# Windowed attention on 8 cores: Q and K from quarter-array products, input loads issued at three places, V read in two halves

**Trace summary.** One profiled execution on the slowest core, in us unless ns is written; L12 is line 12 of the kernel. 1 busy time (PEld: TensorE's weight loads), 2 busy tenths in 40 slices (PEclk: granted clock), 3 DMA queues, 4 the chain that ended last, 5 costly groups with the idle time before them and its releaser, 6 DMA issues. The chain is left out here.

```text
span 1157.7 us, 54295 instructions; the slowest of 8 cores (1133.1 to 1157.7 us)
## 1 busy us (share of the span) xinstructions
PE 1050.5 (91%) x21790; PEld 882.0 (76%) x21790; DVE 932.7 (81%) x2891; ACT 867.9 (75%) x1726; POOL 850.2 (73%) x1163
## 2 busy tenths in 40 slices
PE   7989999999989998999999999899999998999886
PEld 7767877777777777878777777777787877778775
DVE  5867888889878888988888988888798888888612
ACT  4867887787777787878778778888777887878630
POOL 4758778877867877886777787787688777778522
PEclk8989999999999999999999999999999999999977
DMA  3566777778777777776777777776777776776752
GB/s 78 134 175 179 187 196 204 199 197 217 188 195 194 196 200 201 199 200 185 212 188 204 204 203 197 194 203 185 200 212 187 203 208 182 202 201 180 179 144 85
DMA packets 278508, 216.95 MB, mean 187 GB/s; under 512 B 107506, under 2 KB 242162, under 8 KB 278260
## 3 DMA queue, kind: packets, MB, share of 16 engines
q1 hardware_dynamic: 193012, 192.25, 61.8%
q10 hardware_dynamic: 85248, 21.24, 8.4%
HBM read 93.07 MB, written 82.58 MB: 152 GB/s over the span
## 5 line engine op out<-in xcount | busy, mean ns | idle before, releaser
L442 ACT ACTIVATE kmask<-ps 32x360 f32<-32x360 f32 x512 | 236.3, 461 | 16.7 <-PE ps L710 12.2
L354 POOL TENSOR_TENSOR wgt<-prob,total 128x144 f32<-128x144 f32 x512 | 239.0, 499 | 10.6 <-DVE total L617 10.4
L773 PE MATMUL ps<-turned,vd 128*32 128x72 f32 x8192 | 200.6, 237 | 44.5 <-DMA turned<-flat 41.0
L773 PEld LDWEIGHTS ps<-turned,vd 128*32 128x32 f32 x8192 | 162.6, 148 | 70.2 <-DMA turned<-flat 49.3
L710 PE MATMUL ps<-xn,wqk_s 128*128 128x360 f32 x512 | 178.4, 471 | 18.6 <-ACT vnat L432 18.0
L328 POOL TENSOR_TENSOR gn_rstd<-gn_var,minus_half 128x4 f32<-128x4 f32 x128 | 129.6, 1012 | 68.9 <-DVE gn_var L585 59.0
L364 POOL TENSOR_TENSOR hid_sq<-hid 128x324 f32<-128x324 f32 x64 | 46.5, 726 | 176.3 <-ACT hid L472 176.3
L759 PE MATMUL ps<-cst,wgt 128*128 128x128 f32 x1024 | 170.0, 289 | 1.1 <-issue 0.6
L448 ACT ACTIVATE prob<-prob 128x576 f32<-128x576 f32 x128 | 87.9, 687 | 108.2 <-POOL xres L386 55.4
L421 ACT ACTIVATE qbd<-ps,cst 128x480 f32<-128x480 f32 x256 | 159.1, 676 | 3.3
L368 POOL TENSOR_TENSOR ln_rstd<-ln_var,minus_half 108x12 f32<-108x12 f32 x64 | 145.3, 2271 | 17.4 <-DVE ln_var L636 16.9
(11 more groups left out here) (52 smaller groups left out, 1886.9 us busy)
## 6 DMA issues: line engine op xcount, KB each, us to landing
turned<-flat SPq DMA_DIRECT2D x512, 72.0 KB, 3.7
o_scr<-att SPq DMA_DIRECT2D x128, 288.0 KB, 4.8
canvas<-o_scr SPq DMA_DIRECT2D x64, 576.0 KB, 5.4
vd<-v_scr SPq DMA_DIRECT2D x512, 64.0 KB, 2.6
v_scr<-vnat SPq DMA_DIRECT2D x64, 360.0 KB, 3.9
xin<-in_x ACTq DMA_DIRECT2D x192, 108.0 KB
out_y<-xres SPq DMA_DIRECT2D x64, 324.0 KB
cst<-in_consts SPq DMA_DIRECT2D x1, 131.0 KB, 3.5
```

Source lines behind the costliest of these rows:

```text
L354: ins = nc.gpsimd.tensor_tensor(view(wgt[j], 0, P, w * PAIRS * P + hh * KEYS + 2 * w, (BLOCK, 16), (5, 3), (1, 3)), view(prob[j], 0, P, hh ...
L442: ins = nc.scalar.activation(kmask[j][n * 32:n * 32 + 32, n * QCOLS:(n + 1) * QCOLS], ps[n * 32:n * 32 + 32, KB:KB + QCOLS], ACT.Copy)
L773: ins = nc.tensor.matmul(view(ps, 64 * e + 32 * hp, 32, OB + a * 4 * NT, (16 * NT, 2), (1, 4 * NT)), view(vd[s % VRING], 0, P, at, (VREST, ...
```

**Starting point.**

| what | value |
| --- | --- |
| time, median of 3 runs | 1150.66 us (1150.42 to 1152.93) |
| the profiled execution: its time | 1159.54 us |
| the profiled execution: span of its slowest core | 1157.7 us |
| PE (TensorE matmul) busy | 1050.5 us (91%) |
| PEld (weight load) busy | 882.0 us (76%) |
| DVE (VectorE) busy | 932.7 us (81%) |
| ACT (ScalarE) busy | 867.9 us (75%) |
| POOL (GpSimd) busy | 850.2 us (73%) |
| Q and K products, L710, 128*128, 512 instructions | 178.4 us busy |
| copy of K, L442 / of Q, L421 | 236.3 / 159.1 us busy |
| mean granted TensorE clock, eight cores | 0.978 to 0.992 |

**Reference program.**

```python
def _L0_conv_ref(x, w_qkv, pos_embedding, w1, b1, ln_g, ln_b, w2, b2):
    qkv = jnp.einsum('bhwc,oc->bhwo', x, w_qkv)
    win = qkv[:, ri[:, None, :, None], ri[None, :, None, :], :]
    win = win.reshape(b, GRID * GRID, WS * WS, 3 * INNER)
    q, k, v = jnp.split(win, 3, axis=-1)
    q, k, v = (to_heads(q), to_heads(k), to_heads(v))
    attn = jnp.einsum('bhwid,bhwjd->bhwij', q, k) * HEAD_DIM ** (-0.5) + bias
    attn = jax.nn.softmax(attn, axis=-1)
    out = jnp.einsum('bhwij,bhwjd->bhwid', attn, v)
    ...
    canvas = canvas.at[:, ri[:, None, :, None], ri[None, :, None, :], :].add(tmp)
    h1 = jnp.einsum('bhwc,oc->bhwo', canvas, w1) + b1
    ...
    return jnp.einsum('bhwc,oc->bhwo', h1, w2) + b2

x = x + _L0_conv_ref(_gn(x), ...)
```

**Modification.**

- Q and K: the weight is stored once per copy (128 x 128 for both, in place of 128 x 256), and each product becomes two, of 64 input rows and 64 output rows: copy e of the images uses rows 64e to 64e + 63 and writes output half n ^ e, so that the four products of a half-step stand on the four quarters of the array. K's halves come out exchanged, and the copy of K reads them with `(n ^ 2)`.
- The three input loads of a step are issued at three places of ScalarE's order: before the first exponential, after the first copy of Q, and where all three stood.
- The eight reads of V on SyncE's queue become four, then the output's read and the first placing, then four.

```diff
--- before.py
+++ after.py
@@ -101,7 +101,7 @@
 
         ident = sb("ident", P)
         minus_half = sb("minus_half", PARTS * 4)
-        wqk_s = sb("wqk_s", 2 * P)
+        wqk_s = sb("wqk_s", P)
         wv_s = sb("wv_s", P)
         cst = sb("cst", consts.shape[1])
         blocks = cst[:, 0:4]
@@ -232,21 +232,21 @@
                 sp.dma_start(bass.AP(v_scr[q], 0, [[VPX, GP], [GP * VPX, 2], [1, VPX]]),
                              view(vnat[q], 0, GP, 0, (VPX, 2), (1, VPX))).then_inc(v_put[q], 16)
 
-            def get_v(s):
+            def get_v(s, kk):
                 q = s % 2
 
-                after(sp, av_done[3], s - VRING + 1)
-                sp.wait_ge(v_put[q], landed(s))
-                if s == 0:
-                    sp.wait_ge(v_pad, 32)
-                    sp.wait_ge(v_zero, VRING)
-                for kk in range(2):
-                    for g in range(2):
-                        for hh in range(2):
-                            src = bass.AP(v_scr[q], (kk * GP + g * (GP // 2)) * VPX + hh * VRUN,
-                                          [[VPX, KEYS], [10 * VPX, 4], [1, VRUN]])
-                            sp.dma_start(view(vd[s % VRING], (kk * 2 + g) * BLOCK + hh * KEYS, KEYS, hh * VRUN,
-                                              (VPX, 4), (1, VRUN)), src).then_inc(v_in[s % VRING], 16)
+                if kk == 0:
+                    after(sp, av_done[3], s - VRING + 1)
+                    sp.wait_ge(v_put[q], landed(s))
+                    if s == 0:
+                        sp.wait_ge(v_pad, 32)
+                        sp.wait_ge(v_zero, VRING)
+                for g in range(2):
+                    for hh in range(2):
+                        src = bass.AP(v_scr[q], (kk * GP + g * (GP // 2)) * VPX + hh * VRUN,
+                                      [[VPX, KEYS], [10 * VPX, 4], [1, VRUN]])
+                        sp.dma_start(view(vd[s % VRING], (kk * 2 + g) * BLOCK + hh * KEYS, KEYS, hh * VRUN,
+                                          (VPX, 4), (1, VRUN)), src).then_inc(v_in[s % VRING], 16)
 
             def place_w(s, j):
 
@@ -277,11 +277,13 @@
                 if runs(t - LAG_PUT):
                     put_o(t - LAG_PUT)
                 if runs(t - LAG_SCORE):
-                    get_v(t - LAG_SCORE)
+                    get_v(t - LAG_SCORE, 0)
                 if runs(t - LAG_PUT):
                     get_o(t - LAG_PUT)
                 if runs(t - LAG_TURN):
                     place_w(t - LAG_TURN, 0)
+                if runs(t - LAG_SCORE):
+                    get_v(t - LAG_SCORE, 1)
                 if runs(t - LAG_PROJ):
                     put_v(t - LAG_PROJ)
                 if runs(t - LAG_TURN):
@@ -440,7 +442,7 @@
                 after(act, scored[j], s)
                 for n in range(4):
                     ins = nc.scalar.activation(kmask[j][n * 32:n * 32 + 32, n * QCOLS:(n + 1) * QCOLS],
-                                               ps[n * 32:n * 32 + 32, KB:KB + QCOLS], ACT.Copy)
+                                               ps[(n ^ 2) * 32:(n ^ 2) * 32 + 32, KB:KB + QCOLS], ACT.Copy)
                 ins.then_inc(k_copied[j], 1)
 
             def exponential(s, j):
@@ -471,12 +473,12 @@
                 after(act, hid_squared, s)
                 nc.scalar.activation(hid[:, :], ps[:, HB:HB + HCOLS], ACT.Identity, bias=b1_mid[:, :]).then_inc(hid_copied, 1)
 
-            def load_x(s):
+            def load_x(s, n):
                 slot = s % XRING
 
-                after(act, biased, s - XRING + 1)
-                for n in range(XPARTS):
-                    nc.scalar.dma_start(view(xin[slot], 0, XROWS, n * 4 * C, (C, 4), (1, C)), x_v[s][n]).then_inc(x_in[slot], 16)
+                if n == 0:
+                    after(act, biased, s - XRING + 1)
+                nc.scalar.dma_start(view(xin[slot], 0, XROWS, n * 4 * C, (C, 4), (1, C)), x_v[s][n]).then_inc(x_in[slot], 16)
 
             def gelu(s):
                 q = s % 2
@@ -506,11 +508,15 @@
                     copy_av(t - LAG_TURN - 1, 1)
                 if runs(t - LAG_TURN):
                     copy_w(t - LAG_TURN, 1)
+                if runs(t + 2):
+                    load_x(t + 2, 0)
                 if runs(t - LAG_SCORE):
                     exponential(t - LAG_SCORE, 0)
                 if runs(t - LAG_PROJ):
                     copy_k(t - LAG_PROJ, 0)
                     copy_q(t - LAG_PROJ, 0)
+                if runs(t + 2):
+                    load_x(t + 2, 1)
                 if runs(t - LAG_TURN - 1):
                     copy_av(t - LAG_TURN - 1, 2)
                 if runs(t - LAG_TURN):
@@ -522,7 +528,7 @@
                 if runs(t - LAG_TURN):
                     copy_w(t - LAG_TURN, 3)
                 if runs(t + 2):
-                    load_x(t + 2)
+                    load_x(t + 2, 2)
                 if runs(t - LAG_SCORE):
                     exponential(t - LAG_SCORE, 1)
                 if runs(t - LAG_PROJ):
@@ -530,8 +536,9 @@
                     copy_q(t - LAG_PROJ, 1)
 
 
-            load_x(0)
-            load_x(1)
+            for s in range(2):
+                for n in range(XPARTS):
+                    load_x(s, n)
             act.wait_ge(halves_ready, 2)
             for j in range(2):
                 nc.scalar.activation(turned[j][:, :], view(nought, 0, P, 0, (0, BLOCKS * 2 * TCOLS)), ACT.Copy).then_inc(turned_zero, 1)
@@ -707,8 +714,10 @@
                 after(pe, q_copied[1 - j], s + j)
                 pe.wait_ge(v_copied[j], s + 1)
                 for n, to in ((1, KB), (0, QB)):
-                    ins = nc.tensor.matmul(ps[:, to:to + QCOLS], wqk_s[:, n * P:(n + 1) * P],
-                                           xn[s % 2][:, j * QCOLS:(j + 1) * QCOLS], start=True, stop=True)
+                    for e in range(2):
+                        half = n ^ e
+                        ins = nc.tensor.matmul(ps[64 * half:64 * half + 64, to:to + QCOLS], wqk_s[64 * e:64 * e + 64, n * C:(n + 1) * C],
+                                               xn[s % 2][64 * e:64 * e + 64, j * QCOLS:(j + 1) * QCOLS], start=True, stop=True)
                 ins.then_inc(qk_done[j], 1)
 
             def project_v(s, j):
@@ -880,10 +889,10 @@
     w = np.asarray(L0_conv_w_qkv).reshape(3, HEADS, HD, C)
 
 
-    wqk, wv = np.zeros((2, C, 2, 2, 2, 2, HD), f32), np.zeros((2, C, 2, HD, 2, 2), f32)
+    wqk, wv = np.zeros((2, C, 2, 2, 2, HD), f32), np.zeros((2, C, 2, HD, 2, 2), f32)
     for e in range(2):
         for n in range(2):
-            wqk[e, :, n, e] = w[n].reshape(2, 2, HD, C).transpose(3, 1, 0, 2)
+            wqk[e, :, n] = w[n].reshape(2, 2, HD, C).transpose(3, 1, 0, 2)
         wv[e, :, :, :, :, e] = w[2].reshape(2, 2, HD, C).transpose(3, 1, 2, 0)
 
 
@@ -917,7 +926,7 @@
 
     arrays = {
         "x": np.ascontiguousarray(x),
-        "wqk": wqk.reshape(P, 2 * P),
+        "wqk": wqk.reshape(P, P),
         "wv": wv.reshape(P, P),
         "bias_tab": bias_tab.reshape(P, 15),
         "w1_rows": np.ascontiguousarray(np.concatenate([w1, w1], axis=0)),
```

**Forecast.** The prediction took TensorE to bound the steady stretch, with ScalarE close behind. Of 73 us saved on TensorE it counted 45, plus 8 for the transfers, 53 together: 1150.7 - 53 = 1098 us, range 1055 to 1147.

**After the run.** The kernel now needs 1.5% less time.

The changed kernel took 1132.84 us (median of 4 runs, 1130.15 to 1136.16), the kernel before 1150.54 us beside it; the ratio is 0.985 with a 95% interval of 0.981 to 0.989. That is 17.7 us faster, a third of the 53 us that were forecast.

What follows compares the result with a forecast made beforehand.

Steps and rivals of the forecast that it cites:

- the 53 us that were forecast: Whole kernel: 45 us from TensorE's products plus 8 us for the transfers, from 1150.7 to 1098 us.
- the right sign: Whole kernel: faster given 0.83, same 0.04, slower 0.13.
- 45 of them from TensorE's products: End time: 45 us of TensorE's 73 us saving reach it, since ScalarE's in-order work soon binds.
- 8 from the transfers: Input loads and V's reads: split holds, earlier K copy for j = 1 and first placing issued sooner give 8 us.
- four quarters work together: Q and K products: eight quarter instructions overlap like the scores, about 3.4 at once, taking 0.81 us instead of 1.38.
- the two quarters of one product exclude each other: Q and K products: one shared PSUM bank forces three turns, 2.07 us, adding 88 us, near 1235 us; chance 0.1.
- 73 us of TensorE time: Q and K products on TensorE: 0.57 us less per half-step, over 128 half-steps.
- the prediction's first: Steady stretch: TensorE bounds the kernel, working with few gaps that end on ScalarE or on the placing transfers.
- the loads' holds: ScalarE's queue: three loads hold it 2.60 us in one piece; split, each hold falls where ScalarE often waits anyway.
- ScalarE did not become the limit: ScalarE: close behind TensorE at 974 of 1157.7 us, its in-order work soon binds once TensorE is faster.

**Why the prediction was wrong in size.**

The prediction had the right sign and counted 53 us, 45 of them from TensorE's products and 8 from the transfers. The measured 17.7 us (1150.5 to 1132.8) come from the transfers, none from the products: with the two moves of transfers alone the kernel took 0.983 of the time before, with both parts 0.985, and with the quarter products alone 1.010, that is 10 us more than the 1154.5 us measured beside it.

The main cause is the length of an iteration, from one start of GpSimd's bias addition to the next. In the kernel before, about every second iteration took about 17 us and the others 16.45; the moves bring the long ones down to 16.45 us, a length that TensorE does not set (point 3 below), so that faster products find little to shorten. On core 1, 23 of 52 iterations were under 16.6 us before, 45 with the moves alone and 40 with both parts. So the right sign was in part luck: it came from the term that had been counted at 8 us, not from the one of 45.

**That four quarters work together was right.** The prediction took the overlap from the scores (64 instructions in 1.09 us) and said 0.81 us for the product pair; it took 0.84 in place of 1.38. The rival that the two quarters of one product exclude each other because they write one PSUM bank would have shown 2.07 us, and falls. The Trainium skill, "TensorEngine Tiling (Array Packing)", Gotcha 1, says that different row tiles cannot access one bank at the same time; the two halves of K do write one bank, at different partitions, and the 0.84 us shows no turns, so here the measurement decides.

**The 73 us of TensorE time was mis-sized: it is 27.** The sum took the product's own stretch, 0.57 us over 128 half-steps, and left its neighbours out. From one start to the next the product fell only by 0.446 us (1.212 to 0.766), since the output behind the full-array product had already started before that product's 1.38 us were over; the transposes ahead of it take 0.09 us longer, the output behind it 0.14. That leaves 0.21 us. With the output set ahead of the quarters the transposes were back at 0.493 us from 0.587, and the variance, now behind the quarters, took 0.662 in place of 0.574: the price is paid at the border between work on the full array and work on quarters. Part of it can be seen in the weight loads: idle time ahead of the output's loads went from 4.0 to 69.0 us on core 1. The Trainium skill, "TensorEngine Tiling (Array Packing)", Key Properties, says that a change of the tiling mode drains TensorE; these rows agree with that, without a run that isolates the drain.

**That 45 us of it reach the end was wrong: nothing does.** The step that failed is the prediction's first, that TensorE bounds the kernel because it works with few gaps (the page before has it busy for 91% of the span). Points 1 and 2 say where TensorE's saved time went, point 3 what kept the iterations from becoming shorter:

1. TensorE waits for the placing of the attention weights, which SyncE issues in order behind V's reads and the output's read. Reaching that point earlier, it waits longer. Core 1 of the kernel with the moves alone:

```profile
PE ps L780 <- DMA turned<-flat: 37.2, 36, 3.5
```

and with quarters as well:

```profile
PE ps L782 <- DMA turned<-flat: 54.4, 41, 5.7
```

That is 17 of the 27 us on this core; as a mean of the eight cores the wait rises from 36.4 to 45.6 us, by 9.

2. Behind some of its long waits TensorE's granted clock falls from 2.4 to 1.2 GHz. TensorE's timeline of the changed kernel on core 1:

```profile
473.40 0.44 PE L819 MATMUL ps<-ident,ln_wide 108*128 108x108 f32 x3
475.70 0.78 PE L782 MATMUL ps<-turned,vd 128*32 128x72 f32 x32 [1.85 <-DMA turned<-flat]
476.41 0.79 PE L768 MATMUL ps<-cst,wgt 128*128 128x128 f32 x4
477.13 1.82 PE L751 MATMUL ps<-kmask,qbd 128*30 128x60 f32 x64
```

Busy time of each engine in three stretches of the same core (the stretch, its length, then PE, PEld, DVE, ACT, POOL, the granted clock as a share of full speed, the DMA share and GB/s):

```profile
471.00:475.00 4.00, 2.85 (x49) 1.76 (x42) 3.84 (x16) 3.68 (x8) 3.95 (x6) 1.00 0.94 230
475.00:478.00 3.00, 2.30 (x72) 1.92 (x76) 2.96 (x7) 2.58 (x6) 2.81 (x5) 0.80 0.76 222
478.00:482.00 4.00, 4.00 (x80) 3.67 (x76) 3.73 (x12) 2.83 (x5) 1.19 (x3) 0.72 0.88 211
```

Behind a wait of 1.85 us the scores take 1.82 us instead of 1.09. Not every long wait is followed by this: behind one of 2.32 us that ended at 440.82 us on the same core the granted clock was 1.00 from us 441 to 450. Between us 100 and 1060, as a mean of the eight cores, TensorE spent 23.9 us at 1.2 GHz with quarters and moves, 11.1 with the moves alone, 33.7 with quarters alone and 10.7 before. The 13 us more at half clock lose the work of six: with the 9 above this is an estimate of about 15 of the 27 us.

3. Where the placings come in time, another chain sets the pace. With half of V's reads left out, the kernel took 1118.3 us (0.969) with quarters and 1120.6 us (0.971) on the full array, and in both 49 of 52 iterations on core 1 were under 16.6 us, at about 16.45. With the moves alone, so without any quarter product, 45 of 52 stood there already (43 to 49 on the eight cores, against 23 to 27 in the kernel before). GpSimd's additions on core 1, in the kernel before:

```profile
635.54 1.81 POOL L386 TENSOR_TENSOR xres<-xin,b_row 108x768 f32<-108x768 f32 x1
652.01 1.84 POOL L386 TENSOR_TENSOR xres<-xin,b_row 108x768 f32<-108x768 f32 x1
669.23 1.81 POOL L386 TENSOR_TENSOR xres<-xin,b_row 108x768 f32<-108x768 f32 x1
```

16.47 and 17.22 us from start to start; and with the moves alone, 16.45 and 16.46:

```profile
509.20 1.82 POOL L388 TENSOR_TENSOR xres<-xin,b_row 108x768 f32<-108x768 f32 x1
525.65 1.83 POOL L388 TENSOR_TENSOR xres<-xin,b_row 108x768 f32<-108x768 f32 x1
542.11 1.81 POOL L388 TENSOR_TENSOR xres<-xin,b_row 108x768 f32<-108x768 f32 x1
```

The changed kernel shows how such an iteration is made. VectorE, core 1:

```profile
500.06 0.17 DVE L592 TENSOR_SCALAR gn_var<-gn_ag 128x4 f32<-128x4 f32 x1
...
507.30 1.73 DVE L592 TENSOR_SCALAR gn_var<-gn_ag 128x4 f32<-128x4 f32 x1
...
516.49 0.17 DVE L592 TENSOR_SCALAR gn_var<-gn_ag 128x4 f32<-128x4 f32 x1
```

GpSimd, same core:

```profile
500.30 1.01 POOL L330 TENSOR_TENSOR gn_rstd<-gn_var,minus_half 128x4 f32<-128x4 f32 x1 [1.29 <-DVE gn_var L592]
...
507.20 1.81 POOL L388 TENSOR_TENSOR xres<-xin,b_row 108x768 f32<-108x768 f32 x1
509.12 1.02 POOL L330 TENSOR_TENSOR gn_rstd<-gn_var,minus_half 128x4 f32<-128x4 f32 x1
```

VectorE's variance for the first half releases GpSimd, GpSimd works without a gap until its addition ends at 509.01, VectorE's second variance instruction stands still until then (509.03), and VectorE works on without a gap to the next first variance at 516.49: 16.43 us, with no TensorE instruction in the chain. No saving on TensorE shortens such an iteration.

This chain is not the only limit. With the addition moved to the end of GpSimd's iteration the median iteration fell to 16.1 us on core 1, so the chain had set the 16.45; but the kernel took 0.991 of the time before, and 0.984 on the full array: the waits for placings stood at 69.3 and 56.9 us, and longer iterations, some of 18 to 22 us, came between the short ones. Several limits lie within a few per cent of each other.

**The 8 us for the transfers were too few; it is about 20.** The moves alone give 1.7%. The prediction let the loads' holds fall where ScalarE waits anyway. In fact one load issued singly holds the queue for 0.31 us, three in one piece 2.60, and the 105 us that ScalarE lost ahead of its exponential on core 1 shrank to 0.7. No run moved the three loads without splitting them, so what the shorter holds and what the new places are worth apart stays open. With quarters in place, the single loads took the ratio from 1.010 to 0.994 and the divided reads of V from 0.994 to 0.985; the second is put down to the order of SyncE's queue, where the first placing no longer stands behind eight reads of V. That is argued, not shown: TensorE's wait for placings, as a mean of the eight cores, was 55.1 us with the quarters alone and 45.6 in the changed kernel, but 36.9 before and 36.4 with the moves alone. ScalarE did not become the limit, as the prediction had it: in the changed kernel it waits 89.1 us for V's products alone on the slowest core.

What stays open: how much the clock costs by itself. No run held the waits and changed only the clock, so its six microseconds are worked out, and that the quarters are slower in two of four pairs (by 1.0% and 0.8%) is explained by longer waits and half clock in their traces, not isolated.

**What to carry to other kernels.**

A busy share of 91% does not make an engine the limit: before pricing a saving on it, look for a chain of the other engines that closes on itself within one iteration, as a row of equal iteration lengths shows it, and for a queue on which the engine will then wait. Price a change of the array's shape from start to start, with the neighbours on both sides, not by the length of the changed instructions. Issuing a group of transfers one by one between compute instructions can be worth more than faster matmuls: here 1.6% (loads issued singly, beside the kernel with the quarters alone) against nothing.

**What was not expected of the hardware.**

- A 4-column VectorE instruction that takes 0.17 us took 1.73 us while GpSimd's addition ran, and ended with it (509.03 and 509.01 us). With the addition moved away, the instruction that met another GpSimd instruction ended with that one instead. VectorE, core 1:

```profile
570.11 0.17 DVE L592 TENSOR_SCALAR gn_var<-gn_ag 128x4 f32<-128x4 f32 x1
...
577.78 0.60 DVE L592 TENSOR_SCALAR gn_var<-gn_ag 128x4 f32<-128x4 f32 x1
```

GpSimd:

```profile
577.63 0.73 POOL L366 TENSOR_TENSOR hid_sq<-hid 128x324 f32<-128x324 f32 x1 [1.32 <-ACT hid L474]
```

  It ended at 578.38 us, the GpSimd instruction at 578.36. The trace counts the standstill as busy time: VectorE's busy time rose from 932.7 to 948.6 us with the same work, and the two variance instructions of each step took 88.7 us of it before and 104.5 after. The Trainium skill, "SBUF — State Buffer", Who interferes with whom, says that a VectorE instruction in a mode with two ports and GpSimd exclude each other for a whole instruction; the rows agree as to the whole instruction, and no run here shows the mode.
- One input load holds ScalarE's queue for 0.31 us, three in a row held it for 2.09 us on average, in one step for 2.60.
- Between full-array neighbours the quarter products (64 x 64) cost 0.09 us ahead of them and 0.14 behind, counted from start to start; with the output ahead and the variance behind it was 0.13 and 0.09.
